# A mixture of experts behind linear attention: router logits from 16 appended columns, and empty rows copied from memory to memory on two queues

**Profile.** One profiled execution on the slowest core, in us unless ns is written; L12 is line 12 of the kernel. 1 busy time (PEld: TensorE's weight loads), 2 busy tenths in 40 slices (PEclk: granted clock), 3 DMA queues, 4 the chain that ended last, 5 costly groups with the idle time before them and its releaser, 6 DMA issues.

```text
span 300.3 us, 4136 instructions
## 1 busy us (share of the span) xinstructions
PE 172.8 (58%) x968; PEld 146.2 (49%) x969; DVE 151.3 (50%) x715; ACT 102.8 (34%) x315; POOL 145.7 (49%) x170
## 2 busy tenths in 40 slices
PE   5757948776778938401049756865578566570000
PEld 5436737554556726300048655865568465570000
DVE  3696826656445736327026752553346325220596
ACT  2435825544444634202013332343243214130240
POOL 3000374556373672774005666765755566354270
PEclk9596975979775887555559968779969777675555
DMA  6990010111010110112333322323332231100994
GB/s 183 292 273 5 19 50 33 47 35 41 31 48 27 44 55 18 55 44 71 106 89 99 99 79 80 81 72 80 102 84 81 70 94 42 34 23 17 340 346 145
DMA packets 32216, 26.53 MB, mean 88 GB/s; under 512 B 4252, under 2 KB 28577, under 8 KB 32192
## 3 DMA queue, kind: packets, MB, share of 16 engines
q1 hardware_dynamic: 25040, 15.43, 19.3%
q0 software_dynamic: 4352, 8.47, 8.8%
q10 hardware_dynamic: 2800, 2.37, 2.5%
HBM read 14.57 MB, written 12.21 MB: 89 GB/s over the span
## 4 chain that ended last, share of the span: by engine, by line
issue 49%; PE 19%; SPq 9%; DVE 8%; another core or an unknown queue 5%; DMA 4%; ACT 3%; POOL 1%; DVEq 0%; POOLq 0%; ACTq 0%
PE bank L896 10%; PE bank L908 6%; DVE xa L241 5%; PE bank L883 3%; SPq L262 2%; SPq L248 2%; DMA yg<-expert_results 2%; DVE hT L695 1%; SPq L253 1%; SPq L252 1%; ACT sg L456 1%; SPq L256 1%; POOL expert_results L341 1%; ACT xeT L451 1%
## 5 line engine op out<-in xcount | busy, mean ns | idle before, releaser
L341 POOL DMA_INDIRECT expert_results<-ye,dst x72 | 72.3, 1004 | 63.5 <-ACT ye L467 44.5
L324 POOL DMA_INDIRECT expert_rows<-xf,slots x64 | 63.1, 987 | 72.3 <-DVE slots L620 53.0
L896 PE MATMUL bank<-xeT,ew 128*128 128x128 f32 x288 | 49.8, 329 | 11.9 <-ACT xeT L451 6.6
L896 PEld LDWEIGHTS bank<-xeT,ew 128*128 128x128 f32 x288 | 45.6, 240 | 14.9 <-ACT xeT L451 7.6
L695 DVE TENSOR_TENSOR hT<-sg,bank 128x256 f32<-128x256 f32 x36 | 15.1, 419 | 56.9 <-ACT sg L456 38.1
L908 PE MATMUL bank<-ew,hT 128*128 128x128 f32 x144 | 28.8, 334 | 21.9 <-DVE hT L695 20.5
L908 PEld LDWEIGHTS bank<-ew,hT 128*128 128x128 f32 x144 | 24.1, 237 | 24.5 <-DVE hT L695 19.5
L797 PE MATMUL bank<-wall,xnT 128*128 128x256 f32 x64 | 25.8, 544 | 14.7 <-issue 10.6
L456 ACT ACTIVATE sg<-bank 128x256 f32<-128x256 f32 x36 | 13.9, 387 | 47.5 <-PE bank L896 23.0
L677 DVE COPY ew<-ew_sb 128x384 f32 x72 | 23.9, 373 | 4.6 <-issue 4.2
L797 PEld LDWEIGHTS bank<-wall,xnT 128*128 128x128 f32 x64 | 15.0, 259 | 19.2 <-issue 12.7
(11 more groups left out here) (124 smaller groups left out, 283.0 us busy)
## 6 DMA issues: line engine op xcount, KB each, us to landing
xe<-expert_rows SPq DMA_DIRECT2D x72, 65.0 KB
yg<-expert_results SPq DMA_DIRECT2D x4, 512.0 KB, 9.1
yg<-expert_results ACTq DMA_DIRECT2D x4, 512.0 KB, 9.7
out_dram<-xa SPq DMA_DIRECT2D x8, 256.0 KB, 3.0
xs<-in_L_attn_x_dram SPq DMA_DIRECT2D x2, 768.0 KB, 9.5
expert_results<-ye,dst POOLq DMA_INDIRECT x72
expert_rows<-tailrows SPq DMA_DIRECT2D x17, 65.0 KB
expert_rows<-xf,slots POOLq DMA_INDIRECT x64
```

The costliest lines, as they stand in the source:

```text
L324: nc.gpsimd.indirect_dma_start(out=xbuf, out_offset=bass.IndirectOffsetOnAxis(ap=slots[:, col:col + 1], axis=0), in_=xf[:, t, :], in_offse ...
L341: nc.gpsimd.indirect_dma_start(out=y2, out_offset=bass.IndirectOffsetOnAxis(ap=dst[:, v:v + 1], axis=0), in_=ye[:, v, :], in_offset=None, ...
L896: ins = mm(banks[2 + p % 2][:, (2 * c + u) * P:(2 * c + u + 1) * P], ew[:, slot_of(i, 2 * p + u, WR), c * D:(c + 1) * D], xeT[:, p % 2, u ...
```

**Starting point.**

| what | value |
|---|---|
| time, median of 3 runs | 299.91 us (297.92 to 303.45) |
| the profiled execution's own time | 302.13 us |
| span of the profiled execution | 300.3 us |
| TensorE busy | 172.8 us (58%) |
| VectorE busy | 151.3 us (50%) |
| GpSimd busy | 145.7 us (49%) |
| ScalarE busy | 102.8 us (34%) |
| mean granted TensorE clock | 0.735 of full speed |
| GpSimd's 64 scatters of rows, first start to last end | 34.31 to 138.82 us |
| first load of expert rows | 150.33 us |

**Reference program.**

```python
x = L0_attn_x                                   # (16, 256, 128)
def attn(h):                                    # h = layernorm(x)
    q, k, v = jnp.split(jnp.einsum('bnd,ed->bne', h, W_qkv), 3, axis=-1)
    q = relu(q) + 1e-6
    k = relu(k) + 1e-6
    kv = jnp.einsum('bnd,bne->bde', k, v)
    z = 1.0 / (jnp.einsum('bnd,bd->bn', q, k.sum(axis=1)) + 1e-6)
    return jnp.einsum('bne,fe->bnf', jnp.einsum('bnd,bde,bn->bne', q, kv, z), W_out) + b_out
def ffn(h):                                     # h = layernorm(x + attn), 4096 tokens
    logits = h @ router_w                       # 16 experts
    w, idx = lax.top_k(softmax(logits), 2)
    # a choice counts if its rank in its expert is below the capacity of 640
    # expert: (silu(h @ gate_w) * (h @ up_w)) @ down_w, times w, added up by token
    return combined
x = x + attn(layernorm(x))
x = x + ffn(layernorm(x))
```

**Patch.** The layernorm's centring and the router's weights are folded into the matmuls of the attention. `wall` gets 32 more columns behind V: 16 for (V W_out^T) times the centred router weights, and 16 for the centred router weights themselves. So the sums over keys and the attention carry 16 more columns, and the residual sum `xa` carries the logits, up to the factor of the second layernorm, in its columns 128 to 143. The transposes of `xf`, their copy, the logits' matmuls and their copy are gone; the top two experts are taken from `xa` as soon as it is summed, and the factor is applied at the end, to the differences that go into the softmax. K and V are two matmuls in two banks. The steps of all engines are in a new order with a lag of two steps, and the pieces of the first layernorm are placed between them by hand. The empty rows are written once to a spare block of the buffer and copied from there, 8 by SyncE's and 8 by ScalarE's queue, with 16 pieces of 4,160 bytes for each.

```diff
-    EARLY_STATS = {0: (2, 3, 4), 1: (5, 6, 7, 8, 9), 2: (10, 11, 12), 3: (13, 14, 15)}
+    XNR = 8
+    DE = D + E
+    VC = D + 2 * E
+    GROUPS = (0, 1, 4, 7, 10, 13, 16)
...
+        def in_rows(rows):
+            return rows.rearrange("(a b) w -> a (b w)", a=16)
+
+        def empty_tails(eng, half):
+
+            eng.wait_ge(d_tail, 16)
+            eng.wait_ge(T["tail"], 1)
+            _, rows = nc.values_load_multi_w_load_instructions(
+                tail_i[0:1, half * E // 2:(half + 1) * E // 2], engines=[eng.engine], min_val=0, max_val=SPARE - BLK,
+                skip_runtime_bounds_check_because="an expert keeps NTOK rows at most of its PITCH")
+            for r in rows:
+                eng.dma_start(in_rows(xbuf[bass.ds(r, BLK), :]), in_rows(xbuf[SPARE:SPARE + BLK, :])).then_inc(d_tails, 16)
...
             sp.dma_start(xbuf[SPARE:SPARE + BLK, :], tailrows[:, :]).then_inc(d_tail, 16)
-            sp.wait_ge(T["tail"], 1)
...
-            for r in rows:
-                sp.dma_start(xbuf[bass.ds(r, BLK), :], tailrows[:, :]).then_inc(d_tail, 16)
+            empty_tails(sp, 0)
...
             def scatter_rows(g):
+                pool.wait_ge(S["xf"], g + 1)
                 pool.wait_ge(S["tag"], g + 1)
...
+            def values(q):
+                return banks[2][:, 0:TB * VC].rearrange("p (t c) -> p t c", t=TB)
 
             def v_copy(q):
-                act.wait_ge(S["k"], q + 1)
...
+                need(act, S["M"], q - R + 1)
+                cast("v", "V", q, vsb[:, q % R, :, 1:], values(q)[:, :, 0:DE])
+
+            def x_logits(q):
+                act.wait_ge(S["sd1"], group_of(q) + 1)
+                for j in range(TB):
+                    t = TB * q + j
+                    ins = nc.scalar.activation(xs[:, t, D:], values(q)[:, j, DE:], ACT.Copy, scale=sd1[:, t:t + 1])
+                ins.then_inc(S["lx"], 1)
...
-            def xfT_copy(q):
-                cast("cT2", "T2", q, xfT[:, q % R, :], banks[1][:, 0:N])
-
-            def logits_copy(q):
-                cast("lg", "R", q, lgt[:, tiles(q), 0:E], banks[6][:, 0:TB * E].rearrange("p (t e) -> p t e", t=TB))
...
+            nc.scalar.activation(wall[:, D + 2 * D + E:], banks[6][:, 0:E], ACT.Copy).then_inc(c_wc, 1)
...
+            nc.scalar.activation(woT[:, D:], banks[6][:, E:2 * E], ACT.Copy).then_inc(c_wc, 1)
+            nc.scalar.activation(bias_bc[:, D:], banks[6][:, 2 * E:3 * E], ACT.Copy).then_inc(c_wc, 1)
+            xnT_copy(0)
...
-            order = [(m_copy, 1), (logits_copy, 3), (log_of, 2), (xnT_copy, 0), (more_deviations, 0), (deviations_of, 2), (xf_of, 2),
-                     (v_copy, 0), (xfT_copy, 2)]
+            for s in STEPS:
+                at(v_copy, s - 1)
+                in_between(s, "v")
+                if s > 0:
+                    at(xnT_copy, s)
+                in_between(s, "cT")
+                at(x_logits, s - 1)
+                in_between(s, "lx")
+                at(log_of, s - 2)
+                in_between(s, "ln2")
+                at(deviations_of, s - 2)
+                in_between(s, "rs2")
+                at(m_copy, s - 1)
+                in_between(s, "ms")
+                at(xf_of, s - 2)
+                in_between(s, "xf")
+
+            empty_tails(act, 1)
+            act.wait_ge(T["z"], 2)
...
             def top_of(q):
-                dve.wait_ge(S["lg"], q + 1)
+                dve.wait_ge(S["x1"], q + 1)
                 for t in range(TB * q, TB * q + TB):
-                    ins = nc.vector.max(lgt[:, t, E:E + 8], lgt[:, t, 0:E])
+                    ins = nc.vector.max(top8[:, t, :], xa[:, t, D:])
...
-            order = [(st2_of, 2), (slots_of, 4), (ag2_of, 2), (top_of, 3), (index_of, 3), (nb2_of, 2), (den_of, 1), (onehot_of, 3),
-                     (tag_of, 3), (zz_of, 1), (seen_first, 3), (seen_second, 3), (add_bias, 0), (k_of, 0), (q_of, 0), (x1_of, 1), (sel_of, 3)]
+            for s in STEPS:
+                at(den_of, s - 2)
+                in_between(s, "den")
+                at(zz_of, s - 2)
+                at(x1_of, s - 2)
+                in_between(s, "x1")
+                at(k_of, s - 1)
+                at(st2_of, s - 2)
+                in_between(s, "st2")
+                at(top_of, s - 2)
+                at(ag2_of, s - 2)
+                at(index_of, s - 2)
+                in_between(s, "ix")
+                at(onehot_of, s - 2)
+                at(seen_first, s - 2)
+                in_between(s, "s1")
+                at(nb2_of, s - 2)
+                at(add_bias, s - 1)
+                in_between(s, "xb")
+                at(q_of, s)
+                in_between(s, "q")
+                at(sel_of, s - 2)
+                in_between(s, "sel")
+                at(tag_of, s - 2)
+                at(seen_second, s - 2)
+                at(slots_of, s - 2)
+                in_between(s, "slots")
...
+            mm(banks[6][:, 0:E], center[:, :], rw_sb[:, :], start=True, stop=True)
...
-            run(STEPS, [(logits_of, 3), (xn_transposed, 0), (o_of, 1), (kv_of, 0), (q_of, 0), (xf_transposed, 2), (rank_of, 3),
-                        (m_of, 0)])
+            xn_transposed(0)
+            pe.wait_ge(c_wc, 4)
+            mm(banks[5][:, 0:DE], wqkv_sb[:, 2, :], woT[:, :], start=True, stop=True).then_inc(c_w, 1)
+            for s in STEPS:
+                if s > 0:
+                    at(xn_transposed, s)
+                at(m_of, s - 1)
+                at(q_of, s)
+                at(rank_of, s - 2)
+                at(o_of, s - 1)
+                at(k_of, s)
+                at(v_of, s)
```

More of the change, by code:

```diff
@@ L70, in linear_attention_moe @@
         wout_sb = sb("wout_sb", [P, D])
-        wall = sb("wall", [P, 3, D])
-        woT = sb("woT", [P, D])
-        bias_bc = sb("bias_bc", [P, D])
+        wall = sb("wall", [P, 2 * D + VC])
+        woT = sb("woT", [P, DE])
+        bias_bc = sb("bias_bc", [P, DE])
+        bias_col = sb("bias_col", [P, 1])
+        center = sb("center", [P, P])
         rw_sb = sb("rw_sb", [P, E])
@@ L95, in linear_attention_moe @@
         tailrows = sb("tailrows", [P, W])
-        xs = sb("xs", [P, NT, D])
-        xa = sb("xa", [P, NT, D])
+        xs = sb("xs", [P, NT, DE])
+        xa = sb("xa", [P, NT, DE])
         xf = sb("xf", [P, NT, W])
@@ L115, in linear_attention_moe @@
         rs1 = sb("rs1", [P, NT])
+        sd1 = sb("sd1", [P, NT])
         nb1 = sb("nb1", [P, NT])
@@ L119, in linear_attention_moe @@
         lv2 = sb("lv2", [P, R, TB])
-        rs2 = sb("rs2", [P, R, TB])
+        rs2 = sb("rs2", [P, NT])
         nb2 = sb("nb2", [P, R, TB])
-        xn = sb("xn", [P, R, TB, D])
+        xn = sb("xn", [P, XNR, TB, D])
         xnT = sb("xnT", [P, R, N])
@@ L186, in linear_attention_moe, with at, group_of @@
         out_t = out.rearrange("b (t p) d -> p (b t) d", p=P)
[L188 to L194, removed]
+        def at(stage, q):
+            if 0 <= q < NB:
+                stage(q)
+        STEPS = range(0, NB + 2)
         def tiles(q):
             return slice(TB * q, TB * q + TB)
-        def chunk_of(q):
-            return next(c for c in range(4) if q < CHUNKS[c + 1])
+        def group_of(q):
+            return next(c for c in range(len(GROUPS) - 1) if q < GROUPS[c + 1])
         def table_of(eng, tab, i, last):
@@ L240, in add_choice @@
         def add_choice(k, j, signal):
-            nc.vector.scalar_tensor_tensor(out=xa[:, j, :], in0=yg[:, j, k, :], scalar=wts[:, j, k:k + 1], in1=xa[:, j, :],
+            nc.vector.scalar_tensor_tensor(out=xa[:, j, 0:D], in0=yg[:, j, k, :], scalar=wts[:, j, k:k + 1], in1=xa[:, j, 0:D],
                                            op0=ALU.mult, op1=ALU.add).then_inc(signal, 1)
@@ L256, in _ @@
             sp.dma_start(xbuf[SPARE:SPARE + BLK, :], tailrows[:, :]).then_inc(d_tail, 16)
-            sp.wait_ge(T["tail"], 1)
-            _, rows = nc.values_load_multi_w_load_instructions(
-                tail_i[0:1, 0:E], engines=[sp.engine], min_val=0, max_val=SPARE - BLK,
-                skip_runtime_bounds_check_because="an expert keeps NTOK rows at most of its PITCH")
-            for r in rows:
-                sp.dma_start(xbuf[bass.ds(r, BLK), :], tailrows[:, :]).then_inc(d_tail, 16)
+            empty_tails(sp, 0)
             sp.wait_ge(T["rows"], 1)
@@ L265, in _ @@
             first_rows = table_of(sp, row_i, 0, SPARE)
-            sp.wait_ge(d_tail, 16 * (E + 1))
+            sp.wait_ge(d_tails, 16 * E)
             sp.wait_ge(d_sc, 16 * NT * K)
@@ L384, in xn_of @@
             def xn_of(q):
-                act.wait_ge(S["nb1"], chunk_of(q) + 1)
-                need(act, S["T"], q - R + 1)
+                act.wait_ge(S["nb1"], group_of(q) + 1)
+                need(act, S["T"], q - XNR + 1)
                 for j in range(TB):
                     t = TB * q + j
-                    ins = nc.scalar.activation(xn[:, q % R, j, :], xs[:, t, :], ACT.Identity,
```

(102 more changed lines are left out.)

86 lines of the change are left out of this document (40 added, 46 removed).

**After the run.** The edit saved 3.8% of the run time.

The changed kernel takes 291.87 us as the median of 10 runs (286.41 to 293.95), the kernel before 300.18 us (297.92 to 303.45, 10 runs): 8.3 us or 2.8% less by the medians. The ratio on record is 0.9619 with a 95% interval of 0.955 to 0.9688, 3.8% faster, because it compares the fast runs of each kernel alone, those within 1.5% of its fastest (in the mean 288.4 and 299.8 us, three of the ten of the changed kernel). The profiled execution took 291.52 us, with a span of 289.5 us and a mean granted clock of 0.743.

What follows compares the result with a forecast made beforehand. The prediction took the chain through the attention and routing steps, not GpSimd's scatters, as the bound, followed by the empty-row copies. It summed 299.9 - 12.9 (steps) - 5.1 (copies) = 281.9 us, predicting 282 us, range 271 to 293 us.

Steps and rivals of the forecast that it cites:

- The step that failed first: Start of routing: first slots come no earlier, as preparation and moved statistics eat the gain of two steps less lag.
- The second failed step: Attention and routing stage: a step falls from 6.56 to 5.7 us, saving 12.9 us over 15 steps.
- The third term: Empty-row copies before the experts' loads: two queues of 8 need half of 10.27 us, saving 5.1 us.
- The strongest counter-case: Attention and routing steps: engines wait in turn; step 7.0 us, preparation 4 us more, 305 us; chance of slower 0.05.

**Why the prediction was right in its direction and wrong in its terms.**

The main cause of the gain is a delay that is taken away once. The logits are now part of the attention sum, so the choice of experts follows in the same step: the slots, the rows that the choices get in the buffer, come 3.9 us after the first attention sum (14.1 us before), and 4.2 us after the last (13.4 us before). The last attention sum itself comes at 120.52 us, 1.2 us later than before. With the choice put back by two steps, and everything else of the change kept, the kernel took 296.86 us (291.39 to 299.37), which gives back 5.0 us of the 8.3 us that the change gains by the medians; its first slots came at 33.5 us, as before, and its first load of expert rows 8.5 us later than in the changed kernel.

The step that failed first: the prediction held the first slots to come no earlier, because preparation and moved statistics would eat what two steps less of lag give. They came at 23.98 instead of 33.2 us. The longer preparation cost 1.07 us (the first attention sum at 20.10 instead of 19.03 us), the shorter way behind it gave 10.3 us (3.9 instead of 14.1 us). A lag of two steps was priced at nothing, where the rows of before had 14.1 us from the first attention sum to the first slots to take it from.

The second failed step: the prediction held that a step of the attention and routing stage would take 5.7 us, between GpSimd's floor of 5.15 us and the 6.56 us of before, for a gain of 12.9 us. (The 6.56 us was read from the first scatter to the last slots; from slots to slots it is 6.64 us.) Measured was 6.72 us against 6.64 us, and from attention sum to attention sum 6.70 us against 6.69 us: no gain. The estimate took the step of before as a sum of work from which a part could be taken. With GpSimd's scatters put behind the steps, the old order takes 4.39 us from one attention sum to the next and the new one 4.48 us. So the work alone does not make 6.7 us: some 2.2 us of the changed step, and 2.3 us of the old one, come from the scatters beside it. And the new order is by itself no shorter: it takes TensorE's busy time from 48.30 to 39.19 us in 50 us, but then TensorE waits in each step for a copy by VectorE, which is busy for 45.79 us of them. That VectorE became the limit is read from these waits; no run took work off VectorE.

The third term, 5.1 us for copying the empty rows on two queues, was right in its mechanism and too large for the changed kernel. With the copies alone changed in the kernel before, they took 5.9 us instead of 10.27 us, and the first load followed the sums for the empty rows after 9.7 us instead of 14.3 us, 4.6 us less (3.1 us by the medians of the whole time). With the rest of the change in place the same way took 14.4 us on one queue and 12.3 us on two, 2.1 us less (0.6 us by the medians, within the spread of the runs). In the profiled execution of the changed kernel the two queues needed 9.32 and 7.58 us. What slowed them there was not found.

The strongest counter-case, that the tighter order makes every engine wait for the next, had TensorE's new wait for VectorE right, but the step stayed at 6.7 us instead of the 7.0 us it named, and the preparation cost 1.07 us instead of 4. The total of 282 us was 10 us too low: by the traces the 12.9 us of the step were not there, the copies gave 3.0 us less than their 5.1, and the way behind the attention, which gave 9.2 us at the end, was set to zero. That the time still came out faster, and 1.1 us inside the range of 271 to 293 us, is luck: a gain that was priced at nothing stood in for one that did not come.

**What to carry to other kernels.**

In a pipeline of steps, price two things apart: the time per step, and the way from a step's last shared result to the output that the next stage waits for. Work taken off an engine changes the first only if that engine sets it, while a shorter lag is paid back once, at the end, whatever the step takes. Before a step's time is put down to its work, look at what runs beside it: moving the suspected neighbour behind the steps costs one run and gives the undisturbed step.

**What the runs showed of the hardware.**

Beside GpSimd's indirect DMAs TensorE's results came late. In the changed kernel an engine started up to 6.3 us after the end of the matmuls that it needed (V's matmuls stand at 70.24 to 70.95 us, ScalarE's copy of them at 77.22 us), in the kernel before the longest wait of this kind was 3.4 us, and single steps took 8 to 11 us in both. The ends of matmuls are modelled in a trace, so whether the matmuls ran late or only their signal came late can't be told. With the scatters moved behind the steps the changed kernel took no step over 5.1 us, and between 24 and 88 us its profile has no such wait. With GpSimd kept busy by additions instead, and the same number of rows written by plain DMAs from another queue, the steps stayed at 4.58 us. So, by one run each, neither a busy GpSimd nor that many rows written by plain DMAs is enough. What is left is the indirect DMA itself: that GpSimd issues it, or that it writes to rows all over the buffer. By which path it holds TensorE's results back no run here shows. The Trainium skill, page "SBUF — State Buffer", section "Who interferes with whom", says that a DMA never contends with a compute engine; it speaks of the ports of the on-chip memory. The plain DMAs agree with it (4.58 us against 4.40 us a step). The scatters (6.72 us a step) show an interference that the section does not name, and whether it lies at those ports is not shown.

The granted clock followed this. From 35 to 85 us it was 1.00, which is 2.4 GHz, in both orders without scatters, and in the mean 0.81 (before) and 0.76 (changed) with them. Stretches of the changed kernel around the wait at 71 us (start and end, length, busy us and count of TensorE, its weight load, VectorE, ScalarE and GpSimd, then the granted clock, the DMA share and GB/s):

```profile
66.00:71.00 5.00, 3.56 (x28) 2.82 (x26) 4.17 (x26) 3.34 (x11) 3.71 (x4) 1.00 0.13 40
71.00:76.00 5.00, 0.17 (x2) 0.00 (x0) 2.50 (x16) 0.00 (x0) 3.78 (x5) 1.00 0.18 57
...
77.70:82.50 4.80, 4.77 (x21) 4.11 (x22) 2.28 (x12) 2.92 (x10) 0.58 (x1) 0.50 0.00 0
83.00:87.00 4.00, 3.32 (x26) 2.65 (x25) 2.44 (x18) 3.10 (x11) 2.94 (x3) 1.00 0.15 50
```

The clock is still full while TensorE stands idle from 71 to 76 us; the matmuls behind the wait run at 0.50, which is 1.2 GHz, and later ones at full clock again. The Trainium skill, page "TensorE: Matmul & The Clock Gate", section "What's actually happening", says that the throttled clock is the default and that activity releases the throttle; the trace agrees. So the fall of the clock comes behind the late result and adds to its cost: the four matmuls with 145 columns took 1.30 us at 77.73 us, and 0.73 us at 83.80 us.
